# Attention denominators summed on VectorE instead of TensorE, and loads of the sweep and the tail in smaller parts and another order

**Profile.** The page is one execution under the profiler, slowest core; times in us unless marked ns, Lnnn a source line. Parts: engine busy times, 40 slices in busy tenths (PEclk is TensorE's granted clock), DMA queues, the critical chain, the costliest instruction groups (busy, mean ns, idle before and its releaser), DMA issues.

```text
span 2618.1 us, 105940 instructions; the slowest of 8 cores (2600.4 to 2618.1 us)
## 1 busy us (share of the span) xinstructions
PE 2405.6 (92%) x48731; PEld 1432.8 (55%) x48731; DVE 840.6 (32%) x1356; ACT 2224.9 (85%) x2675; POOL 104.7 (4%) x112
## 2 busy tenths in 40 slices
PE   5999788999999999999999999899999998999899
PEld 2455444566556656665665555555555555555444
DVE  4666673222122222221222212121211212344565
ACT  3334466999999999999999999999999999999373
POOL 1000001000000000000000000000000004000100
PEclk9999999999999999999999999999999999999999
DMA  9422786231322142132115112312221226010301
GB/s 187 138 66 66 222 261 195 103 134 44 90 92 81 35 140 83 51 105 78 44 51 187 67 67 99 107 51 83 99 99 42 92 75 163 3 34 10 91 33 65
DMA packets 68623, 244.47 MB, mean 93 GB/s; under 512 B 20820, under 2 KB 27092, under 8 KB 51800
## 3 DMA queue, kind: packets, MB, share of 16 engines
q1 hardware_dynamic: 31496, 185.10, 20.7%
q0 software_dynamic: 36256, 52.43, 9.2%
q10 hardware_dynamic: 432, 0.16, 0.0%
HBM read 214.61 MB, written 41.94 MB: 98 GB/s over the span
## 4 chain that ended last, share of the span: by engine, by line
ACT 52%; PE 38%; DVE 4%; DMA 3%; issue 3%; DVEq 0%; POOL 0%; SPq 0%; ACTq 0%; POOLq 0%
ACT Pr L1279 51%; PE PS L994 7%; PE PS L973 6%; PE PS L1032 5%; PE PS L808 4%; PE PS L792 3%; PE PS L1003 3%; PE PS L1141 2%; PE PS L1151 2%; DMA Vp<-x_k 2%; DVE bst L366 1%; PE PS L1059 1%; PE PS L776 1%; DMA xT_d<-xTg 1%; PE PS L1131 1%
## 5 line engine op out<-in xcount | busy, mean ns | idle before, releaser
L1279 ACT ACTIVATE Pr<-PS 128x912 bf16<-128x912 f32 x2304 | 1922.0, 976 | 63.4 <-PE PS L973 63.2
L973 PE MATMUL PS<-qT,kT 64*128 64x228 bf16 x9216 | 700.0, 261 | 112.8 <-ACT Pr L1279 101.4
L994 PE MATMUL PS<-Pr,Vp 128*32 128x228 bf16 x18432 | 754.7, 264 | 18.2 <-issue 14.2
L973 PEld LDWEIGHTS PS<-qT,kT 64*128 64x128 bf16 x9216 | 328.5, 94 | 573.4 <-ACT Pr L1279 487.5
L1003 PE MATMUL PS<-Pr,f 128*32 128x228 bf16 x9216 | 623.5, 259 | 3.6 <-issue 3.5
L994 PEld LDWEIGHTS PS<-Pr,Vp 128*32 128x32 bf16 x18432 | 403.9, 95 | 172.6 <-issue 166.0
L1032 PE MATMUL PS<-xTg,wkq 128*32 128x512 bf16 (+1 forms) x4704 | 316.5, 369 | 0.0
L533 DVE TENSOR_SCALAR kT<-PS,tab_s 128x512 bf16<-128x512 f32 x112 | 84.1, 751 | 576.9 <-PE PS L1032 576.9
L1003 PEld LDWEIGHTS PS<-Pr,f 128*32 128x32 bf16 x9216 | 252.4, 98 | 5.1 <-issue 4.5
L792 PE MATMUL PS<-wvB,xTg 128*128 128x512 bf16 x648 | 156.9, 388 | 0.0
L1032 PEld LDWEIGHTS PS<-xTg,wkq 128*32 128x32 bf16 x4704 | 120.3, 95 | 37.2 <-issue 0.5
(11 more groups left out here) (167 smaller groups left out, 1655.9 us busy)
## 6 DMA issues: line engine op xcount, KB each, us to landing
xTg<-xT_d SPq DMA_DIRECT2D x112, 1024.0 KB, 4.9
Vp<-x_k SPq DMA_DIRECT2D x13, 2048.0 KB, 16.3
v_d<-vst POOLq DMA_DIRECT2D x32, 512.0 KB, 6.2
xT_d<-xTg SPq DMA_DIRECT2D x16, 1024.0 KB, 8.8
Vp<-v_d POOLq DMA_DIRECT2D x32, 512.0 KB, 8.7
E<-x_k SPq DMA_DIRECT2D x3, 2048.0 KB, 14.8
wkq<-w_qk POOLq DMA_DIRECT2D x16, 256.0 KB, 8.1
kT<-x_k SPq DMA_DIRECT2D x2, 2048.0 KB, 17.1
```

The source lines that it names most:

```text
L973: m = e.matmul(PS[:, o:o + CW], kT[64 * h:64 * h + 64, k0:k0 + 128], qT[64 * h:64 * h + 64, qs:qs + CW], start=True, stop=True, tile_posit ...
L994: m = e.matmul(PS[32 * q:32 * q + 32, 3072:3072 + CW], Vp[:, v0 + 32 * q:v0 + 32 * q + 32], Pr[:, a:a + CW], start=(t == 0 and kb == 0), s ...
L1279: a = e.activation(out=Pr[:, 912 * (i % 6):912 * (i % 6) + 912].rearrange("p (h m) -> p h m", h=2), in_=bank(2 * (i % 3), 2).rearrange("p ...
```

**Old kernel.**

| what | before |
|---|---|
| median of 3 runs | 2624.05 us (2618.17 to 2636.51) |
| profiled execution, time and span | 2620.01 us, 2618.1 us |
| spans of the 8 cores | 2600.4 to 2618.1 us |
| TensorE (PE) busy | 2405.6 us (92%) |
| ScalarE (ACT) busy | 2224.9 us (85%) |
| VectorE (DVE) busy | 840.6 us (32%) |
| ScalarE's exponentials (L1279), 2304 of them | 1922.0 us busy, 63.4 us idle before them |
| DMA from 262 to 440 us | 40.57 MB, mean 228 GB/s |
| TensorE busy from 260 to 370 us | 83.81 of 110 us |

**Task.**

```python
h = layernorm(x)
v = h @ w_v + b_v
# local attention in windows of 64 tokens, with its own q and k
wout = softmax(wq @ wk.T * 64**-0.5 + w_bias) @ v
# global attention over all 8192 tokens, a bias per key
out = softmax(q @ k.T + g_bias) @ v
x = x + (wout + out) @ w_out + b_out
# channel mixing with a shift by one token
h = layernorm(x); prev = shift(h)
xr = mu_r * h + (1 - mu_r) * prev
xk = mu_k * h + (1 - mu_k) * prev
x = x + sigmoid(xr @ W_r.T) * (square(relu(xk @ W_k.T)) @ W_v.T)
```

**Modification.** The matmul of the weight sums with a constant matrix `sel` (float32, into bank 7) and its copy back are replaced by four VectorE copies between neighbouring quarters of rows and one add. In the sweep, group 8 of x is loaded before group 7, xT of group 4 is stored before these loads are issued, and the statistics follow the order 6, 8, 7, 9, one group in each step. The loads of V, of the four late weights and of x for the tail are issued in parts, each after the last use of what it overwrites.

```diff
-LOOK = {5: (7,), 6: (8, 9)}
+LOOK = {4: 8, 5: 7, 6: 9, 7: 10, 8: 11, 9: 12, 10: 13, 11: 14, 12: 15}
+def stat_no(g):
+    return {7: 8, 8: 7}.get(g, g)
...
-            for g in (1, 2, 3, 4, 5, 6, 8, 9, 7, 10, 11, 12, 13, 14, 15):
+            for g in (1, 2, 3, 4, 5, 6, 8, 7, 9, 10, 11, 12, 13, 14, 15):
...
-                for q in {3: (0,), 4: (1,), 5: (2,), 6: (3,), 7: (4, 5), 10: (6, 7)}.get(
+                for q in {3: (0,), 4: (1,), 5: (2,), 6: (3, 4), 9: (5,), 10: (6, 7)}.get(
...
-            for i in range(NOWN):
-                if i == 0:
-                    e.wait_ge(s_v, BPP * (NP - 1))
-                if i == 1:
-                    e.wait_ge(s_ud, UBASE[NP - 1])
-                if i == 3:
-                    e.wait_ge(s_v, BPP * NP)
-                e.dma_start(out=XT[i].rearrange("p (j m) -> p j m", j=4),
+                    if p == 4 and g % 4 == 2:
+                        e.dma_start(out=xt_blk(2, g // 4), in_=x_rows(2, g // 4)).then_inc(s_tx[2], 16)
...
+            for j in range(4):
+                e.wait_ge(s_v, BPP * (NP - 1) + 3 + 2 * j)
+                e.dma_start(out=xt_blk(0, j), in_=x_rows(0, j)).then_inc(s_tx[0], 16)
+            for j in range(4):
+                e.wait_ge(s_v, BPP * (NP - 1) + 12 + 3 * j)
+                e.dma_start(out=xt_blk(1, j), in_=x_rows(1, j)).then_inc(s_tx[1], 16)
+            for j in range(4):
+                e.wait_ge(s_v, BPP * NP - BPC + (8 * j + 7) // 3 + 1)
+                e.dma_start(out=xt_blk(3, j), in_=x_rows(3, j)).then_inc(s_t3[j], 16)
...
+                if j == 1:
+                    vector_rstd(e, 6)
+            vector_stats(e, 8, 0)
...
+        def vector_sums(e, ci):
+            e.wait_ge(s_vd, ci + 1)
+            for q in range(4):
+                r = 32 * (q ^ 1)
+                e.tensor_copy(out=vd[32 * q:32 * q + 32, 684:912], in_=vd[r:r + 32, 228:456]
+                              ).then_inc(s_dd, 1)
+            e.wait_ge(s_dd, 5 * ci + 4)
+            e.tensor_tensor(out=vd[:, 684:912], in0=vd[:, 228:456], in1=vd[:, 684:912], op=AL.add
+                            ).then_inc(s_dd, 1)
...
-            e.wait_ge(s_dd, ci + 1)
-            e.tensor_copy(out=vd[:, 684:912], in_=bank(7)[:, 0:228]).then_inc(s_dc, 1)
-            e.wait_ge(s_dc, ci + 1)
+            e.wait_ge(s_dd, 5 * (ci + 1))
...
+                if k == 1 and ci > 0:
+                    vector_sums(e, ci - 1)
...
-        def tensor_sums(e, ci, n):
-            e.wait_ge(s_vd, ci + 1)
-            if UDONE[n] > 0:
-                e.wait_ge(s_ue, UDONE[n])
-            e.matmul(bank(7)[:, 0:CW], sel[:, :], vd[:, CW:2 * CW], start=True, stop=True
-                     ).then_inc(s_dd, 1)
...
+                if p >= 2:
+                    e.wait_ge(s_v, BPP * (p - 1) + 5 * i + 1)
                 a = 8192 * (p % 2) + 2048 * i
...
-            e.wait_ge(s_s, TPP * (NP - 1))
-            pool_whole(e, w_o, "w_out", s_wo)
-            e.wait_ge(s_v, BPP * (NP - 1))
-            pool_whole(e, w_k, "f_wkT", s_wk)
+                if p == 5:
+                    for c in range(8):
+                        e.wait_ge(s_v, BPP * 5 + 24 + 8 * c)
+                        pool_part(e, w_k[:, 1024 * c:1024 * (c + 1)], "f_wkT", c, s_wk)
+            for c in range(8):
+                e.wait_ge(s_s, TPP * (NP - 1) + 3 * c)
+                pool_part(e, w_o[:, 1024 * c:1024 * (c + 1)], "w_out", c, s_wo)
...
-                    e.wait_ge(s_s, TPP * NP)
-                    pool_whole(e, w_v2, "f_wvT", s_wt)
+            for c in range(8):
+                e.wait_ge(s_ud, tail_unit("op", 7, 1) + 1 + c // 2)
+                pool_part(e, w_r[:, c, :], "f_wrT", c, s_wr)
+            for c in range(8):
+                e.wait_ge(s_s, TPP * NP - TPC + 4 * c + 4)
+                pool_part(e, w_v2[:, 1024 * c:1024 * (c + 1)], "f_wvT", c, s_wt)
+                if c % 2 == 1:
+                    j = c // 2
+                    e.wait_ge(s_t3[j], 16)
+                    e.tensor_tensor(out=xt_blk(3, j), in0=xt_blk(3, j), in1=BO[:, :], op=AL.add
                                     ).then_inc(s_xb, 1)
```

More of the change, by code:

```diff
@@ L113, in chunk_of @@
     return (HQ + 128 * (b + 1) - 1) // CW
-UDONE = [0]
-for _s in STEPS:
-    UDONE.append(UDONE[-1] + sum(1 for (_, _, c1) in _s if c1 == 8))
-LOOK = {5: (7,), 6: (8, 9)}
+LOOK = {4: 8, 5: 7, 6: 9, 7: 10, 8: 11, 9: 12, 10: 13, 11: 14, 12: 15}
+def stat_no(g):
+    return {7: 8, 8: 7}.get(g, g)
 SU = [0, 26, 52, 78, 120] + [127 + 5 * i for i in range(12)]
@@ L144, in build_program @@
         ("tab", [128, 122], F32),
-        ("ident", [128, 128], BF16), ("sel", [128, 128], F32),
+        ("ident", [128, 128], BF16),
     ):
@@ L175, in build_program @@
         idf = en(nc.sbuf_tensor("idf", [128, 128], F32))
-        sel = en(nc.sbuf_tensor("sel_s", [128, 128], F32))
         ones16 = en(nc.sbuf_tensor("ones16", [128, 64], BF16))
@@ L217, in build_program @@
         s_ud, s_ue = sem("s_ud"), sem("s_ue")
-        s_vd, s_dd, s_dc, s_rc, s_nt, s_o = sem("s_vd"), sem("s_dd"), sem("s_dc"), sem("s_rc"), sem("s_nt"), sem("s_o")
-        s_tx = [sem("s_tx%d" % i) for i in range(4)]
+        s_vd, s_dd, s_rc, s_nt, s_o = sem("s_vd"), sem("s_dd"), sem("s_rc"), sem("s_nt"), sem("s_o")
+        s_tx = [sem("s_tx%d" % i) for i in range(3)]
+        s_t3 = [sem("s_t3_%d" % i) for i in range(4)]
         s_nm0 = sem("s_nm0")
@@ L272, in xt_blk, with x_rows @@
             return XT[g][:, 1024 * j:1024 * (j + 1)]
+        def x_rows(g, j):
+            return g_["x_k"][512 * g + 128 * j:512 * g + 128 * (j + 1), :]
         def w_half(t, h):
@@ L330, in sync_program @@
                                 ).then_inc(s_xl[m % 2], 16)
-            for i in range(NOWN):
-                if i == 0:
-                    e.wait_ge(s_v, BPP * (NP - 1))
-                if i == 1:
-                    e.wait_ge(s_ud, UBASE[NP - 1])
-                if i == 3:
-                    e.wait_ge(s_v, BPP * NP)
-                e.dma_start(out=XT[i].rearrange("p (j m) -> p j m", j=4),
[L340 to L346, removed]
+                    if p == 4 and g % 4 == 2:
+                        e.dma_start(out=xt_blk(2, g // 4), in_=x_rows(2, g // 4)).then_inc(s_tx[2], 16)
+            e.dma_start(out=BO[:, :], in_=g_["b_out"].broadcast_to((128, 1024))).then_inc(s_bo, 16)
+            e.wait_ge(s_ud, UBASE[NP - 1])
+            e.dma_start(out=xh, in_=g_["x_k"][2556:2560, :]).then_inc(s_xh, 16)
+            for j in range(4):
[7 more added lines that the diff above has]
+                e.dma_start(out=xt_blk(3, j), in_=x_rows(3, j)).then_inc(s_t3[j], 16)
             for g in range(NOWN):
@@ L363, in vector_stats @@
                 e.wait_ge(s_x0[j], 16)
-            c = 3 * (4 * g + j)
+            c = 3 * (4 * stat_no(g) + j)
             for h in range(2):
@@ L377, in vector_rstd @@
             c = 4 * (g % 4)
-            e.wait_ge(s_sd, g + 1)
+            e.wait_ge(s_sd, stat_no(g) + 1)
             e.reciprocal(out=rs[:, c:c + 4], in_=sd[:, c:c + 4]).then_inc(s_rs, 1)
-            e.wait_ge(s_rs, 2 * g + 1)
+            e.wait_ge(s_rs, 2 * stat_no(g) + 1)
             e.scalar_tensor_tensor(out=nm_[:, c:c + 4],
@@ L438, in vector_sweep @@
             vector_rstd(e, 0)
-            e.wait_ge(s_cst, 32)
+            e.wait_ge(s_cst, 16)
             e.wait_ge(s_id, 16)
@@ L482, in vector_sweep @@
                         vector_stats(e, 2, s - 3)
+                    if g == 3 and 5 <= s <= 8:
+                        vector_stats(e, 6, s - 5)
                     if s == (7 if g == 0 else 6):
@@ L496, in vector_sweep @@
                 vector_v(e, u0 + j, g, j, 0, j == 3)
-                vector_stats(e, 6, j)
+                if j == 1:
+                    vector_rstd(e, 6)
+            vector_stats(e, 8, 0)
             e.wait_ge(s_um, u0 + 5)
@@ L501, in vector_sweep @@
             vector_k(e, u0 + 5, g)
+            vector_stats(e, 8, 1)
             vector_q(e, u0 + 6, g)
+            vector_stats(e, 8, 2)
             e.wait_ge(s_lv, 33)
@@ L508, in vector_sweep @@
                             ).then_inc(s_lnm, 1)
-            vector_rstd(e, 6)
+            vector_stats(e, 8, 3)
             for g in range(NOWN + 1, NG):
                 u0 = SU[g]
-                ahead = LOOK.get(g, (g + 3,) if g + 3 < NG else ())
                 for j in range(4):
                     vector_v(e, u0 + j, g, j, 0, False)
-                    for a in ahead[:1]:
-                        vector_stats(e, a, j)
+                    if j == 0 and g == NOWN + 1:
+                        vector_rstd(e, 8)
+                    if g in LOOK:
+                        vector_stats(e, LOOK[g], j)
                 vector_k(e, u0 + 4, g)
[L518 to L523, removed]
+                if g in LOOK:
+                    vector_rstd(e, LOOK[g])
         def vector_unit(e, u):
@@ L747, in vector_tail @@
                     if g == 0 and d == 3:
```

(45 more changed lines are left out.)

**Outcome.** New time over old: 0.9945, so faster.

The change made the kernel 0.55% faster: the ratio to the kernel before is 0.9945, with a 95% interval of 0.9926 to 0.9964. That is 14 us of the slowest core, from about 2621 to about 2607 us (2606.97 us is the median of the eight executions that enter the comparison). Of all 17 executions the median is 2646.13 us, because in nine of them the cores of one die ran at a lower granted clock; these say nothing of the change. The forecast was 2593 us with a range of 2572 to 2614 us. The time lies in that range and the direction was right, but the forecast gain of 31 us was more than twice the measured one.

The account below looks back on a forecast made before the run. The prediction saw DMA waits limiting the late sweep, ScalarE's exponentials the attention, and a late x load the tail's start. Savings of 17 + 8 + 6 = 31 us took 2624 to 2593 us, range 2572 to 2614 us.

Parts of the forecast that it names:

- The sweep, 17 us: Late sweep: reordering the xT store and x loads removes 17 us of two DMA waits, 21.0 and 16.3 us.
- a load of x needed earlier: Late sweep: x 8 is needed by a statistic about 7 us before it can land.
- a limit by the DMA rate: Late sweep: loads following x 8 run close to the rate the DMA engines reached there; no separate size given.
- The second term: Late sweep: the 16.3 us chain stretch through a load of x that statistics waited for, counted within the 17 us.
- The attention, 8 us: Attention: moving 72 float32 matmul pairs from TensorE to mostly idle VectorE saves 8 of ScalarE's 46.7 us of waits.
- The other side, 2654 us: Rival: no sweep gain, copies delay bank 7 evictions 0.5 us in 72 chunks, losing 36 us; over 1% slower given 0.05.
- The tail, 6 us: Start of tail: x comes in parts, so TensorE's 5.7 us wait before group 3's output projection goes; 6 us.
- the longer chain of the last denominators has room: Tail: the longer chain fits, since the old one ended at 2426.7 us and TensorE was busy until 2429.1 us.

**Why the prediction was right about the direction and wrong about the size.**

The forecast was 31 us: 17 us in the sweep, 8 us in the attention, 6 us in the tail. Measured were 14 us.

**What made the kernel faster.** Mainly the loads in parts. With them alone, and the sweep and the denominators as before, the kernel had a ratio of 0.9944 (0.9922 to 0.9965), 14.7 us less, where the whole change has 0.9945. The other two parts gave 5.5 us (denominators alone, 0.9979) and 3.4 us (sweep alone, 0.9987, interval up to 1.001) when each stood alone. The sum of the three would be 23.6 us, 9.5 us more than measured. A price that only the full change pays is one wait of 9.2 to 10.0 us of ScalarE on every core in the last pass, where VectorE's copies met additions of GpSimd. With these additions held back the mean of the cores came down by 7.2 us, but the slowest core, which is the metric, only by about 3 us, within the noise. The rest of the difference was not traced. In part the gains in the attention do not add up: ScalarE's waits there, 49.0 us before, are 42.7 us with the denominators alone, 39.9 us with the loads alone and 38.1 us with everything and no such wait.

**The sweep, 17 us: the step that failed.** The prediction counted both DMA waits of the chain, 21.0 and 16.3 us, as removable, together 37.3 us, less 7 us for a load of x needed earlier and less a limit by the DMA rate for which it gives no number. The store's wait did go. But the new order put other work in its place, which the prediction did not follow. VectorE now takes the statistics of group 6 during the local attention, where they lie in the chain of waits, and the normalisation of group 5 starts 7 us later (279.1 against 272.2 us in the mean of the cores). And the square root of group 8 stands ahead of the normalisation of group 6 in ScalarE's order: its x landed in time, against the forecast, but VectorE finished the statistics only at 299.3 us, behind the evictions of V, K and Q, and ScalarE stood 7.9 us for them. The first transposed block of group 6 was copied out of PSUM at 303.81 us on core 1, where before the wait for the store had ended at 297.93 us on the same core and at 301.46 us on the slowest. The wait was exchanged, not removed. What the new order gained, 10 us, it gained between the normalisations of groups 7 and 9 (33.2 us before, 23.1 us after), where the statistics of two groups had fallen into one step.

The second term was read wrongly too. 16.3 us was the time of one load of x from its issue to its landing, on the slowest core, and such a load lay in the chain of only three of the eight cores. VectorE itself stood 2.9 us for x on that core from 300 to 440 us, 1.2 us in the mean of the cores, and 4.0 us in the changed kernel, where such loads lie in the chain of seven cores.

Where no load is late the groups follow each other at 11.55 us through VectorE's evictions and statistics, the square root, the normalisation and the transposes. The limit that the prediction named, the rate of the DMA engines, was not the one: with 6 MB less to load in this stretch the sweep ended only 4.1 us earlier, where 6 MB at the measured 228 GB/s are 26 us. Measured for the sweep are 2.2 us in the full change and 4.6 us alone, in one profile each; about 4 us over all profiles.

**The attention, 8 us: the price of the sums was about right, the stage was not, and this step failed too.** Moving the denominators alone cut ScalarE's waits from 49.0 to 42.7 us, near the 8 us forecast. The loads in parts cut them alone to 39.9 us, which the prediction did not have at all: it had no term for the large transfers of the last pass, for which no row shows an engine waiting. In the full change the waits are 51.4 us. The prediction said that VectorE, mostly idle in the attention, would take four copies and an add for each chunk, and did not ask what GpSimd does at the same moment. At 2208 us in the last pass GpSimd was adding the bias to x, and each of the four float32 copies between SBUF rows took 1.6 to 2.3 us where its median is 0.27 us, the add 2.35 us where it takes 0.40 us. The eviction of PSUM bank 7 that TensorE needed next came only behind them, and ScalarE stood 9.25 us. The old form had a copy out of PSUM in that place. With GpSimd's additions held back until these denominators were done, the copies took 1.18 us together, ScalarE's waits in the last pass fell from 20.7 to 10.4 us, and the mean of the cores from 2600.2 to 2593.0 us. So the collision is shown as the cause of that wait. It takes both, slow copies and an eviction behind them: one chunk earlier the copies took 8.37 us as well, with no eviction behind them, and ScalarE did not wait.

The Trainium skill, page "SBUF — State Buffer", section "SBUF: two separate sides", states that VectorE and GpSimd share one pair of SBUF ports, which is locked for a whole instruction; VectorE takes it for operations in a two-port mode, or with two SBUF inputs beside a GpSimd instruction that reads SBUF, and the side that comes second blocks. This case's trace agrees: float32 copies within SBUF and operations with two SBUF inputs took up to the length of one addition, about 2.4 us, while the reciprocal with one input stayed at 1.58 us and an eviction with one of its two inputs in PSUM at 0.69 us beside the same additions.

**The other side, 2654 us.** The prediction feared that the copies delay the evictions of bank 7 in all 72 chunks. They didn't; alone they gained. The copies were slow in two chunks, because of GpSimd, and delayed an eviction that TensorE stood for in one of them, at a price of 9 to 10 us.

**The tail, 6 us: right.** The prediction had the wait of 5.7 us for x going, as x comes in parts. From the last exponential to the first transposes of group 1 it took 36.7 us before and 31.9 us after, 4.8 us less, and that wait is gone. The remark that the longer chain of the last denominators has room was wrong by a little: TensorE waits 1.5 us for them, and with the loads in parts and the old denominators this stretch took 30.0 us.

**What to carry to other kernels.**

Moving small work to an engine with slack is priced by what runs beside it, not by its busy share: look in the timeline at GpSimd wherever VectorE is to copy within SBUF or combine two SBUF operands, above all if an eviction stands behind it. Slow work by itself cost nothing here; find the eviction behind it for which TensorE stands. A wait on a transfer that disappears may be exchanged for the next in-order wait, so follow the consumer's program order to the next thing it needs and write down when that is done. The length of a transfer in a chain of waits is not what its removal gives: look at how long the engine behind it stood, and on how many cores. Large transfers that nothing waits for can still cost time: spread them to where the DMA engines are idle, and check the time in which TensorE waits for nothing the profile shows.

**What the runs showed of the hardware.**

- A float32 copy of 32x228 within SBUF took 0.27 us alone and up to 2.34 us on core 1 beside GpSimd's 128x1024 float32 additions, which themselves took 2.35 to 2.49 us with and without it. Each copy ended about when one addition did, so four short copies took nearly as long as four additions, 8.4 and 8.7 us. With only the denominators moved to VectorE one such copy took 5.6 us. A reciprocal with one SBUF input (1.58 us) and an eviction with one input in PSUM (0.69 us) kept their times.
- While the DMA engines were full (share 1.03, 233 GB/s) TensorE lost up to 3.2 us at a time without waiting for anything that the profile shows. With the same transfers spread (share 0.59) this was not seen. That it is the transfers follows from the kernel in which only the loads were changed; by which way they hold TensorE up was not tested and stays open.
- The lower clock in that stretch came behind the pause, not with the transfers. On core 3 before, the granted clock was 1.00 with the DMA engines full until 2180 us, 0.50 (1.2 GHz) from 2185 to 2190 us, where the pause of 3.2 us ended, and 1.00 (2.4 GHz) again from 2195 to 2200 us at a DMA share of 1.07. In the changed kernel, core 1, it was 0.50 from 2220 to 2230 us, where TensorE stood 8.38 us, at a DMA share of 0.01 or less.
